# Decoder layer on one core: seven PSUM banks as one pool, with a written table of banks and a new order of work on three engines

**Profile.** How to read it: one execution, slowest core, us unless ns; L and a number is a source line. 1 busy time by engine, 2 the same in 40 slices (tenths; PEclk the granted TensorE clock), 3 DMA queues, 4 the chain that set the end, 5 groups by cost and what they waited for, 6 DMA issues and landing times.

```text
span 747.8 us, 33172 instructions
## 1 busy us (share of the span) xinstructions
PE 672.6 (90%) x12468; PEld 431.4 (58%) x12468; DVE 586.6 (78%) x1139; ACT 548.7 (73%) x1123; POOL 471.6 (63%) x507
## 2 busy tenths in 40 slices
PE   6779864999899999999999999999999999998883
PEld 3456531566566666666666666666666666666553
DVE  5768976887588888888887878888788888885597
ACT  4537523788688888888888888888788888887751
POOL 6625424477477777777676777667777777723464
PEclk9989986899999999999999999999999999999997
DMA  7203402579767767687877776777767677761001
GB/s 217 83 2 101 89 16 81 88 172 210 148 103 151 179 142 148 146 164 145 160 146 155 151 145 144 145 166 150 180 155 150 144 160 150 127 109 15 1 1 49
DMA packets 39405, 93.20 MB, mean 125 GB/s; under 512 B 7880, under 2 KB 14536, under 8 KB 39368
## 3 DMA queue, kind: packets, MB, share of 16 engines
q1 hardware_dynamic: 39368, 92.69, 59.1%
HBM read 66.06 MB, written 26.54 MB: 124 GB/s over the span
## 4 chain that ended last, share of the span: by engine, by line
PE 70%; DVE 14%; issue 7%; ACT 6%; DMA 1%; POOL 1%; ACTq 0%; DVEq 0%; POOLq 0%
PE psum L1066 13%; PE psum L1083 12%; PE psum L974 11%; PE psum L962 10%; PE psum L1089 9%; DVE mx L1313 5%; PE psum L954 4%; ACT probs L756 3%; PE psum L905 2%; ACT k L776 1%; DVE rden L1241 1%; PE psum L891 1%; PE psum L982 1%; PE psum L920 1%; DVE k_stack L1452 1%
## 5 line engine op out<-in xcount | busy, mean ns | idle before, releaser
L1313 DVE TENSOR_REDUCE mx<-psum 128x1 f32<-128x500 f32 x672 | 423.8, 673 | 85.8 <-PE psum L974 83.5
L756 ACT ACTIVATE probs<-psum 125x448 f32<-125x448 f32 x768 | 376.0, 544 | 85.9 <-PE psum L1066 84.7
L974 PE MATMUL psum<-kh,q_max 64*128 64x500 f16 (+1 forms) x672 | 149.0, 383 | 15.0 <-DVE mx L1313 14.9
L1083 PE MATMUL psum<-probs,v_ext 125*32 125x112 f32 x3072 | 149.3, 266 | 0.5 <-issue 0.5
L1066 PE MATMUL psum<-q_diag,k_stack 64*128 64x112 f16 x3072 | 143.0, 212 | 3.3 <-ACT probs L756 2.2
L1089 PE MATMUL psum<-probs,v_ext 125*32 125x112 f32 x3072 | 144.6, 260 | 0.0
L580 POOL CAST kh<-k 128x500 f16<-128x500 f32 x96 | 57.9, 603 | 120.4 <-ACT k L776 112.0
L1066 PEld LDWEIGHTS psum<-q_diag,k_stack 64*128 64x128 f16 x3072 | 85.0, 95 | 67.8 <-ACT probs L756 38.7
L568 POOL TENSOR_TENSOR c_hl<-c_in,c_hl 128x500 f16<-128x500 f32 x96 | 110.6, 1152 | 7.7
L586 POOL TENSOR_TENSOR kl<-k,kh 128x500 f16<-128x500 f32 x96 | 107.4, 1148 | 0.0
L1083 PEld LDWEIGHTS psum<-probs,v_ext 125*32 125x32 f32 x3072 | 74.1, 109 | 38.8 <-issue 26.0
(11 more groups left out here) (143 smaller groups left out, 681.2 us busy)
## 6 DMA issues: line engine op xcount, KB each, us to landing
k_stack<-k_halves SPq DMA_DIRECT2D x192, 187.5 KB, 6.3
c_in<-ctx_in SPq DMA_DIRECT2D x32, 750.0 KB, 5.2
k_halves<-kh SPq DMA_DIRECT2D x32, 375.0 KB, 4.8
k_halves<-kl SPq DMA_DIRECT2D x32, 375.0 KB, 5.5
q_stack<-q_halves SPq DMA_DIRECT2D x32, 64.0 KB, 2.4
q_diag<-mT SPq DMA_DIRECT2D x64, 0.8 KB
q_diag<-mT SPq DMA_DIRECT2D x64, 0.1 KB
out<-x_all SPq DMA_DIRECT2D x8, 112.0 KB
```

The costliest lines, as they stand in the source:

```text
L756: nc.scalar.activation(probs[0:KP, t % PBUF, half * 2 * GC:(half + 1) * 2 * GC], scores[k % RING_AT][0:KP, 0:2 * GC], ACT.Exp, scale=SCALE ...
L974: last = nc.tensor.matmul(bank[:, 0:CH], q_max[u][rows, r * P:(r + 1) * P], kh[u][rows, c * CH:(c + 1) * CH], start=True, stop=True)
L1083: nc.tensor.matmul(O[32 * j:32 * j + 32, 0:2 * N], v_ext[u][0:KP, v:v + 32], probs[0:KP, t % PBUF, at:at + 2 * N], start=(t == 0), stop=(t ...
L1313: dve.tensor_reduce(mx[:, r * KC + c:r * KC + c + 1], bank[:, 0:CH], AX.X, ALU.max).then_inc(mx_done, 1)
```

**Starting point.**

| | before |
|---|---|
| median of 3 runs | 757.38 us (754.48 to 761.88) |
| span of the profiled execution | 747.8 us |
| PE busy in it | 672.6 us (90%) |
| DVE busy | 586.6 us (78%) |
| ACT busy | 548.7 us (73%) |
| POOL busy | 471.6 us (63%) |
| granted TensorE clock, mean | 0.970 |

**Task.**

```python
def _L0_xattn_ref(q, k, v, Wq, bq, Wk, bk, Wv, bv, Wo, bo):
    qh = (q @ Wq.T + bq).reshape(bs, -1, H, DK).transpose(0, 2, 1, 3)   # H = 16 heads of DK = 8
    kh = (k @ Wk.T + bk).reshape(bs, -1, H, DK).transpose(0, 2, 1, 3)   # k = v = ctx_1024, (32, 1500, 128)
    vh = (v @ Wv.T + bv).reshape(bs, -1, H, DK).transpose(0, 2, 1, 3)
    scores = jnp.einsum('bhqd,bhkd->bhqk', qh, kh) / math.sqrt(DK)
    attn = jax.nn.softmax(scores, axis=-1)
    out = jnp.einsum('bhqk,bhkd->bhqd', attn, vh)
    concat = out.transpose(0, 2, 1, 3).reshape(bs, -1, D)
    return concat @ Wo.T + bo
```

**Modification.** The three score banks and the ring of four are given up. Banks 0 to 6 are one pool. `PE_ORDER` gives the order of the 46 steps of a batch (T, Z and Y only in even ones), `BANKS` the bank of each output in that order, `ACT_ORDER` (E is one exponential) and `DVE_ORDER` (O is `o_copy`) the order on the other two engines. A wait before a step is worked out from who held its banks last, on whichever engine, and left out where an earlier wait already covers it. P works three key tiles behind S (`LAG`). The order of the 21 M changes: they come as nine pairs and three single ones, four steps to each third of the keys, the single one last in the first two thirds and first in the third (`SHARED_AT`). `EARLY_M` becomes 11. S steps, P steps, K1 and K2, V0 and V1 stand next to each other at places. In the last batch the score halves use banks 0 to 3. GpSimd's and SP's programs and all instructions' sizes stay.

```diff
-EARLY_M = 9
-U1_SHIFT = 3
...
+PE_ORDER = "PMSSPMMKPSMSPPMSTVVSSMPPPSMMKKXPMSZVMYMSPPSMSP"
+ACT_ORDER = "EEEEKEEEEEEVVEEEEEEKKXEEVEEEEEE"
+DVE_ORDER = "MMMMOMMMMTMMMMMMMZMMYMMMM"
+BANKS = (2, 1, 0, 6, 3, 4, 5, 0, 2, 4, 1, 5, 3, 6, 0, 5, 4, 1, 2, 6, 3, 0, 2, 4, 6, 5, 1,
+         3, 4, 0, 1, 2, 3, 6, 5, 4, 0, 5, 2, 1, 3, 4, 0, 6, 4, 5, 1, 2, 3, 0, 6, 2, 4, 3, 5)
+SHARED_AT = (3, 3, 0)
+EARLY_BLOCKS = 6
+LAG = 3
+OFFSET = {"S": 0, "M": 1, "K": 2, "V": 1, "X": 1, "T": -1, "Z": -1, "Y": -1}
+PER = {"S": 2 * KT, "M": NM, "K": KC, "V": KC, "X": 1, "T": 1, "Z": 1, "Y": 1}
...
-VW = 48
-M_ORDER = ((3, 0), (0, 0), (4, 0), (1, 0), (5, 0), (2, 0), (6, 0), (0, 1), (4, 1), (1, 1), (5, 1), (3, 1),
-           (2, 1), (6, 1), (0, 2), (4, 2), (1, 2), (5, 2), (3, 2), (2, 2), (6, 2))
-PAIRS = (1, 3, 5, 7, 9, 12, 14, 16, 19)
-SHARED = MB // 2
-PLAN = ((("M1", "M1", "M1", "K2"), ("M1", "M1"), ()),
-        (("M1", "M1", "V"), ("M1", "M1"), ()),
-        (("M1", "K2", "M1", "M1"), (), ()),
-        (("M2", "K2", "X"), ("M2", "M2", "T"), ()),
-        (("V", "Z"), ("M2", "M2"), ()),
-        (("M2", "M2", "V", "Y"), ("M2", "M2"), ()))
-O_COPY = (0, 1)
...
+def max_blocks():
+    order, groups = [], []
+    for c in range(KC):
+        sides = iter(range(SHARED))
+        for k in range(SHARED + 1):
+            rows = (SHARED,) if k == SHARED_AT[c] else (lambda r: (r, r + SHARED + 1))(next(sides))
+            groups.append(tuple(range(len(order), len(order) + len(rows))))
+            order.extend((r, c) for r in rows)
+    return tuple(order), groups
+M_ORDER, M_GROUPS = max_blocks()
+EARLY_M = M_GROUPS[EARLY_BLOCKS][0]
...
+def batch_plan():
+    groups = iter(M_GROUPS[EARLY_BLOCKS:] + M_GROUPS[:EARLY_BLOCKS])
+    banks = iter(BANKS)
...
+    for kind in PE_ORDER:
+        k = made.get(kind, 0)
+        made[kind] = k + 1
+        if kind == "M":
+            items = next(groups)
+        elif kind == "S":
+            items = (2 * k, 2 * k + 1)
+        elif kind == "P":
+            items = (k - LAG,)
+        else:
+            items = (k,)
+        steps.append((kind, items, () if kind == "P" else tuple(next(banks) for _ in items)))
+    assert next(groups, None) is None and next(banks, None) is None
+    assert made["S"] == made["P"] == KT and made["K"] == made["V"] == KC
...
+def offset(kind, i):
+    return 2 if kind == "M" and i < EARLY_M else OFFSET[kind]
+def active(kind, i, u, s1, s2, before):
+    if kind == "S":
+        return True
+    if kind == "P":
+        return before or i >= 0
+    if kind in PAIR_KINDS:
+        return before and u == 0
+    return s1 if offset(kind, i) == 2 else s2
...
+def needed(items, held, seen):
+    waits = {}
+    for kind, at in items:
+        if at > seen.get(kind, -10 ** 6):
+            waits[kind] = max(waits.get(kind, at), at)
+    seen.update(waits)
+    return waits
+def step_waits(kind, items, banks, held, seen):
+    waits = needed([held[bank] for bank in banks if bank in held], held, seen)
+    for i, bank in zip(items, banks):
+        held[bank] = (kind, place(kind, i))
+    return waits
...
+                def exp(b, k, last):
+                    t, half = divmod(k, 2)
+                    act.wait_ge(s_ready, b * 2 * KT + k + 1)
+                    if half == 0:
+                        wait_past(act, pv_done, b * KT + t - PBUF + 1)
+                    nc.scalar.activation(probs[0:KP, t % PBUF, half * 2 * GC:(half + 1) * 2 * GC],
+                                         score_bank(k, last)[0:KP, 0:2 * GC], ACT.Exp, scale=SCALE).then_inc(p_ready, 1)
...
-                    for m, (one, two, three) in enumerate(plans[u]):
-                        exp(b, 2 * m)
-                        if not s2 and 2 * m in X2T_STEPS:
-                            x2_T(X2T_STEPS.index(2 * m))
-                        copies(one)
-                        exp(b, 2 * m + 1)
-                        copies(two + three)
+                    for kind, k in counted(ACT_ORDER):
+                        if kind == "E":
+                            exp(b, k, not s2)
+                            if not s2 and k % 2 and k // 2 in X2T_STEPS:
+                                x2_T(X2T_STEPS.index(k // 2))
+                        elif kind == "K" and s1:
+                            k_copy(b + 2, k, bank_of(kind, k))
+                        elif kind == "V" and s2:
+                            v_copy(b + 1, k, 1 - u, bank_of(kind, k))
+                        elif kind == "X" and s2:
+                            m_copy(b + 1, bank_of(kind, k))
...
-                def score(b, t, u):
+                def score(b, t, u, last):
                     if t == 0:
                         pe.wait_ge(k_stacked, (b + 1) * 96)
                         pe.wait_ge(qd_ready, b + 1)
                         pe.wait_ge(m_placed, (b + 1) * 64)
-                    wait_past(pe, p_ready, b * 2 * KT + 2 * t - 1)
                     for g in range(G):
                         for half in range(2):
                             rows = slice(HALF * half, HALF * half + HALF)
-                            mm = nc.tensor.matmul(scores[(2 * t + half) % RING_AT][:, g * PAIR:(g + 1) * PAIR],
+                            mm = nc.tensor.matmul(score_bank(2 * t + half, last)[:, g * PAIR:(g + 1) * PAIR],
                                                   k_stack[u][rows, g, t * KP:t * KP + P],
                                                   q_diag[u][rows, g * PAIR:(g + 1) * PAIR], start=True, stop=True)
...
                     if t == 0:
                         pe.wait_ge(v_done, b * 3 + 3)
                         wait_past(pe, o_copied, b)
-                    pe.wait_ge(p_ready, b * 2 * KT + 2 * t + 2)
...
+                def body(b, pair, u, s1, s2, before, state):
+                    held, seen = (dict(part) for part in state)
+                    for kind, items, at in PLAN:
+                        if not active(kind, items[0], u, s1, s2, before):
+                            continue
+                        if kind == "S":
+                            if not s2:
+                                at = tuple(LAST_BANKS[k % 4] for k in items)
+                            release(step_waits(kind, items, at, held, seen), b, pair)
+                            score(b, items[0] // 2, u, not s2)
+                            if not s2 and items[0] // 2 in X2T_STEPS:
+                                x2_T(X2T_STEPS.index(items[0] // 2))
+                        elif kind == "P":
+                            t = items[0]
+                            release(needed([("S", 2 * t + 1)], held, seen), b, pair)
+                            if t < 0:
+                                pv(b - 1, KT + t, 1 - u)
+                            else:
+                                pv(b, t, u)
+                        else:
+                            release(step_waits(kind, items, at, held, seen), b, pair)
+                            for i, bank in zip(items, at):
+                                by = offset(kind, i)
+                                n = pair - 1 if kind in PAIR_KINDS else b + by
+                                unit(kind, i, n, u if by == 2 else 1 - u, banks[bank])
                     if not s2:
-                        pv(b, KT - 2, u)
-                        pv(b, KT - 1, u)
...
+                    state = body(i * 2, i, 0, True, True, True, steady_state())
+                    state = body(i * 2 + 1, i, 1, True, True, True, state)
...
+                    for kind, i in counted(DVE_ORDER):
+                        if kind == "O":
+                            if before and s2:
                                 o_copy(b - 1, 1 - u)
+                            continue
+                        if not active(kind, i, u, s1, s2, before):
+                            continue
+                        bank = bank_of(kind, i)
+                        if kind == "M":
+                            m_max(b + offset(kind, i), i, bank)
+                            if i == NM - 1:
+                                m_row(b + 1)
+                                if not s1:
+                                    dve.wait_ge(y_added, 4 * LAST)
```

More of the change, by code:

```diff
@@ L103 @@
 STORE_ORDER = (0, 1, 3, 2)
-END_SLOT = 3
+END_BANK = 6
 END_UNITS = {2: "T", 4: "Z", 5: "Y"}
@@ L126 @@
-O_COPY = (0, 1)
-def unit_plan(u):
-    made = {"M1": EARLY_M}
-    steps = []
[L133 to L144, removed]
-    return steps
@@ L148, in active @@
[L148 to L165, removed]
+VW = 48
@@ new lines, with counted @@
+PLAN = batch_plan()
+BANK_OF = {(kind, i): bank for kind, items, banks in PLAN for i, bank in zip(items, banks)}
+M_SEQUENCE = [i for kind, items, _ in PLAN if kind == "M" for i in items]
+def counted(letters):
+    made = {}
+    out = []
+    for kind in letters:
+        k = made.get(kind, 0)
+        made[kind] = k + 1
+        out.append((kind, M_SEQUENCE[k] if kind == "M" else k))
+    return out
+def offset(kind, i):
```

(41 more changed lines are left out.)

133 lines of the change are left out of this document (35 added, 98 removed), and 1 row of the table EARLY.

**Predicted.** Bound: TensorE plus a tight handshake with ScalarE and VectorE. Pair 32.2 + 0.9 = 33.1, gain 2.1, 31.4 over 15 pairs, less 1 = 30.4; span 717.4 plus 9.6 gives 727 us, range 706 to 748.

**Outcome.** Run time went down by 3.8%.

| | before | after |
|---|---|---|
| median | 759.63 us (4 runs, 754.48 to 764.73) | 728.89 us (4 runs, 725.03 to 732.75) |
| ratio to before, 95% interval | | 0.962, 0.954 to 0.970 |
| span of the profiled execution | 747.8 | 731.0 |
| pair of batches, mean of 12 pairs | 35.19 | 33.43 |

The change is faster by about 31 us in these runs; in two later series of runs it was 23 us (733.76 against 756.98) and 21 us (738.41 against 759.02). The pair of batches is read from now on between ScalarE's copies of mT, one a batch, over the 24 batches in the middle of the loop. A time is the span plus 1.7 to 1.9 us wherever both were recorded. One run of x_late (747.17 us, the one with its profile) and three of the kernel before in the last two series were in a slower state, and the ratios leave them out.

A forecast was written before the change was run, and what follows sets the result against it.

The forecast's parts named there:

- Floor of TensorE, 32.2: TensorE's pair of batches without waits: work 28.5, row switches 3.2, column switches 0.5; bounds 31.7 and 32.3 us.
- the column switches: TensorE's six changes a pair between 125x32 and 128x128 tiles, taken at 0.08 each: +0.5 us.
- Waits of the handshake, 0.9 a pair: TensorE waiting for banks: 0.5 us in the even and 0.4 in the odd batch, against 1.9 a pair before.
- place_m, nothing: Maxima placement from X to the next batch's first S: with a landing of 1.8 us it fits, no wait added.
- rival B: place_m becomes the wait: landing 3.3, first S waits 1.0 and 1.5 us, pair 35.0, time about 755; 10%.
- The pool and the order: TensorE's gain per pair split between fewer bank waits (1.0 us) and fewer shape switches (1.1 us).
- C: Rival: GpSimd behind a late K2 copy, K0 waits 0.5 and 1.1 us, pair 34.2, time 743; 10%.
- the 93% that I named: Sign: ScalarE busy over 93% with TensorE waiting on probs would mean ScalarE was under-counted.
- D: Rival: shared banks let VectorE and ScalarE stop each other's supply; waits of 0.25 us, eight a batch give 773; 8%.
- A: Rival: no waits at all and free column switches, pair 31.7, gain 52 us, time 706; 15%.
- The 9.6 us "taken as fixed": Gap by which the three-run median 757.4 lies above the profiled span 747.8, added to forecast span 717.4.
- 1 for start and end together: Prologue (two more maxima, one matmul pair) and last batch's end: +1 us together, between 0 and 2.

The follow-up runs named there:

- x_late: Changed kernel with X one step later, behind the P step that follows it: 741.79 us, ratio 0.974 to the kernel before.
- short_load: Changed kernel with load_k bringing only the first half of the key columns from batch 2 on: 709.78 us, ratio 0.937 to the kernel before.
- x_middle: Changed kernel with X between K1 and K2, its copy likewise: 722.12 us, ratio 0.952 to the kernel before; run again, 720.28 us.
- pool_only: Kernel before with seven banks in turn for all outputs, old orders and lag of two kept: 740.35 us, ratio 0.976 to the kernel before.
- order_only: Changed kernel's orders and lag on the old banks, scores on 0 to 2, others on 3 to 6: 847.87 us, ratio 1.118 to the kernel before.
- four_three: Changed kernel with score halves on banks 0 to 3 and other units on 4 to 6: 822.01 us, ratio 1.088 to the kernel before.
- lag_two: Changed kernel with P two key tiles behind S instead of three: 767.60 us, ratio 1.013 to the kernel before.
- the two short kernels: short_load and the same halved load_k in x_middle: 709.78 and 714.27 us, ratios 0.937 and 0.944 to the kernel before.

**Why the prediction was right, and where it was not.**

The time (727 forecast, 728.89 measured; 733.76 and 738.41 in the later series) and the pair (33.1 forecast, 33.43 measured) are near. The direction and the mechanism, fewer waits and fewer switches on TensorE, were right. That the numbers are so near is in part luck: two waits in the pair and two terms outside it were off in opposite ways, as below.

**Floor of TensorE, 32.2: right.** short_load, which has this order and next to no waits, takes 32.41. In every batch K to P and K to X cost 0.09 more than one K matmul to the next (0.21), while P after X starts at once:

```profile
505.05 0.37 PE L1020 MATMUL psum<-c_hl,WkL 128*128 128x500 f16 x1
505.26 0.58 PE L1020 MATMUL psum<-c_hl,WkH 128*128 128x500 f16 x2
505.68 0.37 PE L1020 MATMUL psum<-c_hl,WkL 128*128 128x500 f16 x1
505.98 0.22 PE L1044 MATMUL psum<-ident,m 128*7 128x128 f16 x1
505.99 0.40 PE L1150 MATMUL psum<-probs,v_ext 125*32 125x112 f32 x8
```

P to a single M costs 0.31 where half a P step to the next costs 0.19, so 0.12:

```profile
513.27 0.38 PE L1156 MATMUL psum<-probs,v_ext 125*32 125x112 f32 x8
513.58 0.59 PE L1040 MATMUL psum<-kh,q_max 128*128 128x500 f16 x2
...
516.38 0.37 PE L1150 MATMUL psum<-probs,v_ext 125*32 125x112 f32 x8
516.57 0.38 PE L1156 MATMUL psum<-probs,v_ext 125*32 125x112 f32 x8
```

That is 0.30 a batch, 0.6 a pair, for the column switches, where I took 0.5: the switch is between K and X, not X and P. The Trainium skill's rule that changing the tiling mode drains TensorE (TensorEngine Tiling, Key Properties), by which the six cost 0.6, came out in the sum. The K and X rows above, and these of x_middle, price x_middle's X: between its two K, K to X and back costs 0.46 from one K to the next instead of 0.21.

```profile
416.03 0.37 PE L1020 MATMUL psum<-c_hl,WkL 128*128 128x500 f16 x1
416.33 0.22 PE L1044 MATMUL psum<-ident,m 128*7 128x128 f16 x1
416.49 0.59 PE L1020 MATMUL psum<-c_hl,WkH 128*128 128x500 f16 x2
```

0.25 a batch is 0.5 a pair: 32.41 + 0.5 = 32.9, x_middle's pair.

**Waits of the handshake, 0.9 a pair: mis-sized.** 32.41 less the floor of 32.3 leaves about 0.1 (an estimate, as the floor is). The late reuses that I found on paper are there in the waits view (single M into a score bank: 34 waits of 0.19; score into a maxima bank: 24 of 0.17), but as idle time of the weight load, which overlaps the matmul ahead. Only a small part reaches the start of a matmul.

**place_m, nothing: the step that failed.** I put 3.62 us from X to the fourth issue's end and a landing of 1.8 against a room of 5.4 in odd batches and 5.9 in even ones. The first term measured 3.64 (505.98 to 509.62). The rooms are 5.54 (in short_load X stands at 492.19 and the score at 497.73, without a wait) and 5.67 (489.95 to 495.62), nearly equal. In short_load the score starts as early as 1.87 us after the fourth issue without a wait, so 1.8 is not contradicted there. But I took the landing from a row without asking what else is on the DMA engines at that moment. `load_k`, issued 5 to 6 us ahead with up to 6.3 us to land, is in the earlier trace rows, and I costed it against k_stack's own deadline only. It adds 0.5 to 1.6 us to the landing, at most in every other batch, and the first score waits 0.3 to 1.5 us: 33.43 - 32.41 = 1.0 a pair, 15 us over the loop. This is rival B at less than half its price (2.5 of waits a pair). The two misses, 0.8 too much for one wait and 1.0 too little for the other, cancel; that is luck.

**The pool and the order.** The sum gave the pool 1.0 and the order 1.1 a pair. pool_only shows 1.24 for the pool. From 33.95 to 32.41 is 1.5 for order, lag and written table together, of which the changed kernel collects 0.2 to 0.5 and leaves the rest at the placement. The pool stands alone; the order does not: without the pool it costs 91 us, and without the third tile of lag 34 us against the changed kernel beside it, about half of that at `o_copy`.

**Rivals.** C didn't come: TensorE has no wait with GpSimd's c_hl as releaser, and GpSimd's wait for V is gone but for one of 1.9 us in the whole run, where it was 44.5 us. ScalarE's 89% stayed under the 93% that I named. D's sign came, its price did not: M waits for ScalarE 34 times and S for VectorE 24 times in about 14 batches, but at the weight load. The waits in the two split kernels are not D, since there scores wait only for ScalarE. They show that a bank wait can cost more than the 0.25 that I took: up to 0.8 us at the matmul (order_only and four_three). A, at 31.7 with free column switches, is excluded by the switches' price. k_stack was hidden.

**The 9.6 us "taken as fixed": wrong, and saved by luck.** The span was forecast at 717.4 and the profiled one is 731.0, 13.6 more. The median lies 2.1 below that span (728.89), not 9.6 above it, which is 11.7 the other way. The two errors leave the 1.9 us of the comparison above. Only the 1.75 between span and time is fixed. Before's profiled execution was thus one of about 749.6 us, below all its shown runs, and the profiled one of after, 732.75, the slowest of four. The profiled executions differ by 16.8 us, where 30.4 was forecast, the medians by 31, and the steady pairs explain about 1.76 x 15 = 26. Where the medians have the rest is not shown: only one execution of the kernel before was profiled. The start costs 3.3 us where I took 1 for start and end together; but the first mT copy stands anywhere from 145.9 to 150.9 in the nine profiles of kernels that differ from the changed one by no more than X's place or the short load, so one profile of each says little about it.

**What to carry to other kernels.**

An order of work is to be judged together with its banks. Seven shared banks gained 17 us with the old order; the new order adds 7 on them (and, by the ratios of two series, some 18 with X between the K steps), but loses 66 to 91 on either fixed split. So try both together before the order is thrown out. When a step moves, move what it waits for: in lag_two P0 came earlier and `o_copy` did not. And when a step is moved later, cost the landing of its small transfers against the large transfers that the same queues will hold at that moment, not against a quiet row. A step between two of another tile shape costs two switches, so where it stands decides its price: X between the K steps costs 0.25 us a batch, and is still worth it, since it takes away a wait of 1.0 a pair or more.

**What the hardware showed beyond that.**

In the steady loop four transfers of 0.1 to 0.8 KB land 2.0 us or less after their last issue on empty DMA engines, and 2.4 to 3.5 us in the first profile (up to 4.0 in the two later ones of the same kernel) when six loads of 187.5 KB were issued 5.2 to 6.4 us ahead. The wait comes in every other batch and, as I read it, holds itself: a late first score delays the work behind it, and the next batch's placement then starts 7 us or more after its `load_k` and finds the engines empty. That in the first profile it moved from even to odd batches between 360 and 440 us, in a loop whose program does not change, fits this; no run tests it. The stalls with no releaser early in the loop (up to 3.5 us each) stay unexplained. The fastest kernel that computes everything is x_middle, 720 to 722 us, 36 to 37 us under before in each of two series. short_load, which leaves work out, shows that some 7 us more (0.5 a pair, 15 pairs; 4.5 us between the medians of the two short kernels) lie in keeping `load_k` away from the placement; no kernel that does so and computes everything was run.
